# A four-layer graph network: narrower linear map and paired transposes in the L2 messages, attribute loads of L0 and L1 on two queues

## What was changed

In L0 and L1 SyncE now issues two of the four attribute loads of a unit and ScalarE the other two; each reads its two tile numbers with one call for both.

In the L2 messages:

- `R` and the weight columns are put in another order, so that the first 128 numbers of `R` feed only 64 output columns, the next 128 another 64 (32 of them vectors' third component, 32 the part that is multiplied with the direction), and the last 97 the 128 scalar columns. The three matmuls no longer accumulate into one another.
- The two products that spread one weight over three components become one instruction of 192 elements; a tile has three product instructions instead of four.
- The gathered rows lose the 64 repeated numbers (224 to 160); the two cyclic products that read them are each split into two instructions (256 and 128 elements).
- A transpose in the MLP takes two tiles at once (128 x 128 instead of 128 x 64), so the hidden rows of odd tiles lie in partitions 64 to 127; ScalarE applies silu in two instructions of 64 x 256 instead of one of 64 x 512; odd tiles have weights of their own with the bias row first.
- ScalarE copies the 64 scalar values into a new tile `VV` and 192 columns into `U`, and the values are stored from `VV`.

```diff
+        def load_half(engine, kind, g, m, h):
+            reached(engine, s["hid_ready"], g - RUN + 1)
+            engine.sem_inc(T["past"], 1)
+            _, tiles = nc.values_load_multi_w_load_instructions(T["unit_tile"][0:1, bass.ds(g * STREAMS + 2 * h, 2)], engines=[kind], min_val=0, max_val=S.tiles - 1)
+            for q, t in enumerate(tiles):
+                engine.dma_start(at[m][h * K:(h + 1) * K, q * P:(q + 1) * P],
+                                 attrT[bass.ds(t, 1), :, :].rearrange("o k e -> (o k) e")).then_inc(loaded[m], 16)
...
                 def load(g, i, m):
-                    reached(sp, s["hid_ready"], g - RUN + 1)
-                    sp.sem_inc(T["past"], 1)
-                    for j in range(STREAMS):
-                        t = sp.value_load(T["unit_tile"][0:1, bass.ds(g * STREAMS + j, 1)], min_val=0, max_val=S.tiles - 1)
-                        h, q = j // 2, j % 2
-                        sp.dma_start(at[m][h * K:(h + 1) * K, q * P:(q + 1) * P],
-                                     attrT[bass.ds(t, 1), :, :].rearrange("o k e -> (o k) e")).then_inc(loaded[m], 16)
+                    load_half(sp, mybir.EngineType.SP, g, m, 0)
...
+                for g in range(RUN):
+                    load_half(act, mybir.EngineType.Activation, g, g, 1)
                 for g in range(3):
                     hidden(g, g % 2)
                 with act.Fori(0, n // RUN - 1) as i:
                     for m in range(RUN):
                         g = i * RUN + m
+                        load_half(act, mybir.EngineType.Activation, g + RUN, m, 1)
                         hidden(g + 3, (m + 3) % 2)
                         index(g + RUN, i + 1, m)
...
-        parts = [(P, 0, 256), (P, 32, 256), (R_ - 2 * P + 1, 32, 256)]
+        parts = [(P, 0, 64), (P, 64, 128), (R_ - 2 * P + 1, 128, 256)]
...
-                    turned_v = c.mark(nc.vector.tensor_tensor(three(t2[:, :, :]), three(v[:, :, 2 * NV:5 * NV]), yb(1), ALU.mult))
+                    nc.vector.tensor_tensor(two(t2[:, :, 0:NV]), two(v[:, :, 2 * NV:3 * NV]), y2(1, 1), ALU.mult)
+                    turned_v = c.mark(nc.vector.tensor_tensor(two(t2[:, :, NV:3 * NV]), two(v[:, :, 0:2 * NV]), y2(2), ALU.mult))
...
-                    nc.vector.tensor_tensor(R[q][:, 160:256].rearrange("p (k c) -> p k c", c=NV), w[:, 160:192].unsqueeze(1).to_broadcast([P, 3, NV]),
-                                            dc[b][:, t, NV:4 * NV].rearrange("p (k c) -> p k c", c=NV), ALU.mult)
-                    yield
-                    nc.vector.tensor_tensor(R[q][:, 256:352].rearrange("p (k c) -> p k c", c=NV), w[:, 192:224].unsqueeze(1).to_broadcast([P, 3, NV]),
-                                            m[b][:, t, NS:FEAT].rearrange("p (k c) -> p k c", c=NV), ALU.mult).then_inc(s["r_ready"], 1)
+                    nc.vector.tensor_tensor(R[q][:, 0:192].rearrange("p (k m c) -> p m k c", m=2, c=NV), w[:, 160:224].rearrange("p (m c) -> p m c", c=NV).unsqueeze(2).to_broadcast([P, 2, 3, NV]),
+                                            m[b][:, t, NS:FEAT + 3 * NV].rearrange("p (m k c) -> p m k c", m=2, c=NV), ALU.mult).then_inc(s["r_ready"], 1)
...
-                    nc.scalar.activation(hT[n + n * b][0:H, :], TB[0:H, :], ACT.Silu, scale=gb[:, 2 * n:2 * n + 1], bias=gb[:, 2 * n + 1:2 * n + 2]).then_inc(s["hid_done"], 1)
+                    for r in range(2):
+                        rows = slice(r * H, (r + 1) * H)
+                        ins = nc.scalar.activation(hT[n + n * b][r][rows, :], TB[rows, 0:GE // 2], ACT.Silu, scale=gb[rows, 2 * n:2 * n + 1], bias=gb[rows, 2 * n + 1:2 * n + 2])
+                    ins.then_inc(s["hid_done"], 1)
...
-                    nc.scalar.activation(th[b][:, t, :], UB[q][:, 32:96], ACT.Tanh, scale=0.5)
-                    nc.scalar.activation(U[b][:, t, :], UB[q][:, 0:256], ACT.Copy).then_inc(s["u_copied"], 1)
+                    nc.scalar.activation(th[b][:, t, :], UB[q][:, 128:192], ACT.Tanh, scale=0.5)
+                    nc.scalar.activation(VV[b][:, t, 0:NS], UB[q][:, 192:256], ACT.Copy)
+                    nc.scalar.activation(U[b][:, t, :], UB[q][:, 0:192], ACT.Copy).then_inc(s["u_copied"], 1)
...
-                    for t in range(TG):
-                        ins = nc.tensor.transpose(TB[0:H, t * P:(t + 1) * P], xn[:, (1 - n) * TG + t, :], T["ident"][:, :])
+                    for t in range(0, TG, 2):
+                        slots = xn[:, (1 - n) * TG + t:(1 - n) * TG + t + 2, :].rearrange("p t h -> p (t h)")
+                        ins = nc.tensor.transpose(TB[:, t // 2 * P:(t // 2 + 1) * P], slots, T["ident"][:, :])
...
-                        ins = nc.tensor.matmul(UB[q][:, lo:hi], RT[q][0:n, k * P:(k + 1) * P], wl[0:n, k, lo:hi], start=(k == 0), stop=(k == 2))
+                        ins = nc.tensor.matmul(UB[q][:, lo:hi], RT[q][0:n, k * P:(k + 1) * P], wl[0:n, k, 0:hi - lo], start=True, stop=True)
```

More of the change, by code:

```diff
@@ L1155, in message_phase @@
         stored = [s["stored0"], s["stored1"]]
[L1156 to L1159, removed]
+        w1 = sb("w1", [H + 1, H])
+        w2, w3 = [sb("w2a", [H + 1, H]), sb("w2b", [P, H])], [sb("w3a", [H + 1, 224]), sb("w3b", [P, 224])]
+        wm = sb("wm", [P, 3])
+        gb = sb("gb", [P, 4])
+        wl = sb("wl", [P, 3, P])
         ls = sb("ls", [P, 3])
@@ L1165, in message_phase @@
         turned = [sb(f"turned{b}", [P, TG, 5]) for b in range(2)]
[L1166 to L1169, removed]
+        Gs = [sb(f"Gs{b}", [P, TG, FEAT]) for b in range(2)]
+        Gd = [sb(f"Gd{b}", [P, TG, FEAT]) for b in range(2)]
+        m = [sb(f"m{b}", [P, TG, FEAT + 4 * NV]) for b in range(2)]
         xn = sb("xn", [P, 2 * TG, H])
@@ L1172, in message_phase @@
         rstd, rad, tmp = sb("rstd", [P, 2 * TG]), sb("rad", [P, 2 * TG]), sb("tmp", [P, 2 * TG])
-        hT = [sb(f"hT{q}", [H + 1, GE]) for q in range(3)]
+        hT = [[sb(f"hT{q}a", [H + 1, GE // 2]), sb(f"hT{q}b", [P, GE // 2])] for q in range(3)]
         t1, t2, t3 = sb("t1", [P, TG, 3 * NV]), sb("t2", [P, TG, 3 * NV]), sb("t3", [P, TG, 3 * NV])
@@ L1177, in message_phase @@
         th = [sb(f"th{b}", [P, TG, H]) for b in range(2)]
-        U = [sb(f"U{b}", [P, TG, 256]) for b in range(2)]
+        U = [sb(f"U{b}", [P, TG, 192]) for b in range(2)]
+        VV = [sb(f"V{b}", [P, TG, FEAT]) for b in range(2)]
         sm = sb("sm", [P, TG, H])
@@ L1183, in message_phase @@
         UB = [T["bank"][6], T["bank"][7]]
-        loads = 9
-        parts = [(P, 0, 256), (P, 32, 256), (R_ - 2 * P + 1, 32, 256)]
+        loads = 12
+        parts = [(P, 0, 64), (P, 64, 128), (R_ - 2 * P + 1, 128, 256)]
         per = 2 * (13 + 7 + 5)
@@ L1223, in load_scalars @@
                     sp.dma_start(at[b][:, :], D["attr64"][:, bass.ds((i * 2 + b) * GE, GE)]).then_inc(at_loaded[b], 16)
-                for dst, src in ((w1, D["L2_rw1"]), (w2, D["L2_rw2"]), (w3, D["L2_rw3"]), (gb, D["L2_gb"]), (ls, D["L2_lin_scale"])):
+                for dst, src in ((w1, D["L2_rw1"]), (w2[0], D["L2_rw2"]), (w2[1], D["L2_rw2b"]), (w3[0], D["L2_rw3"]), (w3[1], D["L2_rw3b"]), (ls, D["L2_lin_scale"])):
                     sp.dma_start(dst[:, :], src).then_inc(s["w_loaded"], 16)
+                for h in range(2):
+                    sp.dma_start(gb[h * H:(h + 1) * H, :], D["L2_gb"]).then_inc(s["w_loaded"], 16)
                 for q in range(3):
@@ L1257, in _ @@
                 dve.wait_ge(s["w_loaded"], 16 * loads)
-                for n, w in enumerate((w1, w2)):
-                    nc.vector.reduce_sum(wm[:, n:n + 1], w[:, :], AX.X).then_inc(s["centred"], 1)
-                dve.wait_ge(s["centred"], 2)
+                nc.vector.memset(wm[:, :], 0.0).then_inc(s["centred"], 1)
+                dve.wait_ge(s["centred"], 1)
+                for n, w in enumerate((w1, w2[0], w2[1])):
+                    nc.vector.reduce_sum(wm[0:w.shape[0], n:n + 1], w[:, :], AX.X).then_inc(s["centred"], 1)
+                dve.wait_ge(s["centred"], 4)
                 nc.vector.tensor_scalar(wm[:, :], wm[:, :], 1.0 / H, None, ALU.mult).then_inc(s["centred"], 1)
-                dve.wait_ge(s["centred"], 3)
-                for n, w in enumerate((w1, w2)):
-                    nc.vector.tensor_scalar(w[:, :], w[:, :], wm[:, n:n + 1], None, ALU.subtract).then_inc(s["centred"], 1)
+                dve.wait_ge(s["centred"], 5)
+                for n, w in enumerate((w1, w2[0], w2[1])):
+                    nc.vector.tensor_scalar(w[:, :], w[:, :], wm[0:w.shape[0], n:n + 1], None, ALU.subtract).then_inc(s["centred"], 1)
                 for q in range(3):
@@ L1269, in _ @@
                 for q in range(3):
-                    nc.vector.memset(hT[q][H:H + 1, :], 1.0).then_inc(s["ones_ready"], 1)
+                    nc.vector.memset(hT[q][0][H:H + 1, :], 1.0).then_inc(s["ones_ready"], 1)
+                    nc.vector.memset(hT[q][1][0:H, :], 1.0).then_inc(s["ones_ready"], 1)
                 for q in range(2):
@@ L1295, in geometry, with two, y2 @@
```

(79 more changed lines are left out.)

## The program it belongs to

```python
# L0 (L1 is the same without the cross product, with 16 instead of 64 attributes)
hid = silu(edge_scalars @ fc_w1 * c); w = hid @ fc_w2 * c          # per edge
es, ev = h_s[edge_src], h_v[edge_src]
mid = products of w, es, ev and edge_attr                          # per edge
agg = segment_sum(mid, edge_dst)

# L2, per edge
ms = src_s[edge_src] + dst_s[edge_dst]
mv = src_v[edge_src] + dst_v[edge_dst]
h = silu(ln(edge_scalars @ rw1 + rb1)); h = silu(ln(h @ rw2 + rb2))
w1, w2, w3, w4, w5 = split(h @ rw3 + roff, [64, 128, 160, 192])
o0a = w1 * ms                         # 64
o0b = w4 * (einsum('eud,ed->eu', mv, Y1) / SQ3)      # 32
o1a = (w2 * ms)[:, :, None] * Y1[:, None, :]         # 64 x 3
o1b = w3[:, :, None] * mv                            # 32 x 3
o1c = w5[:, :, None] * (cross(mv, Y1) / SQ2)         # 32 x 3
ls = concat([o0a, o0b]) @ lin_ws + lin_bs            # 128
lv = einsum over channels of concat([o1a, o1b, o1c]) with lin_wv   # 32 x 3
alpha = ls[:, :64]; vs = ls[:, 64:]; vv = lv
```

## Baseline

| | |
|---|---|
| median of 3 runs | 11082.73 us (11078.56 to 11083.88) |
| the profiled execution | 11078.93 us, span 11077.2 us |
| busy share of the span | PE 61%, VectorE 61%, GpSimd 53%, PE weight loads 40%, ScalarE 28% |
| L0 from 500 to 1000 us: busy | PE 323 us, VectorE 302 us, GpSimd 308 us, ScalarE 37 us; granted clock 0.74 |
| L1 from 2500 to 3000 us: busy | PE 341 us, VectorE 276 us, GpSimd 333 us, ScalarE 42 us; granted clock 0.65 |
| L2 messages from 5000 to 5500 us: busy | PE 401 us, VectorE 430 us, GpSimd 303 us, ScalarE 217 us; granted clock 0.97 |

### One profiled run, no edit

The page is one execution under the profiler, slowest core; times in us unless marked ns, Lnnn a source line. Parts: engine busy times, 40 slices in busy tenths (PEclk is TensorE's granted clock), DMA queues, the critical chain, the costliest instruction groups (busy, mean ns, idle before and its releaser), DMA issues. The chain is left out here.

```text
span 11077.2 us, 193953 instructions
## 1 busy us (share of the span) xinstructions
PE 6723.7 (61%) x42486; PEld 4380.7 (40%) x42486; DVE 6737.7 (61%) x20836; ACT 3130.7 (28%) x10411; POOL 5879.5 (53%) x5392
## 2 busy tenths in 40 slices
PE   5666663666662377878787881122556666666664
PEld 2433432444442167777777770000222222222222
DVE  3566663455553378888888882444326666666664
ACT  1000001100000034444444440000115555555553
POOL 2666663466663056666656660000308888888883
PEclk6777776566665589999999995555557777777776
DMA  2444444233335433333333331344337878787886
GB/s 63 122 122 122 122 125 126 75 103 103 104 103 96 41 96 103 103 102 103 104 102 103 104 102 40 113 131 131 40 114 141 144 143 144 142 144 142 144 143 155
DMA packets 1104345, 1234.73 MB, mean 111 GB/s; under 512 B 336129, under 2 KB 914012, under 8 KB 1103910
## 3 DMA queue, kind: packets, MB, share of 16 engines
q0 software_dynamic: 341248, 698.20, 31.1%
q1 hardware_dynamic: 561638, 430.32, 13.9%
q10 hardware_dynamic: 201408, 105.67, 3.5%
HBM read 769.58 MB, written 467.24 MB: 112 GB/s over the span
## 5 line engine op out<-in xcount | busy, mean ns | idle before, releaser
L947 PE MATMUL psum<-L3e_prod,L3e_S 128*128 128x480 f32 x1616 | 1166.7, 842 | 931.3 <-ACT L3e_msg L909 886.7
L793 POOL DMA_INDIRECT agg<-L3e_msg,L3e_idx x808 | 1310.1, 1621 | 246.3 <-issue 215.2
L1252 POOL DMA_INDIRECT msg_Gs<-table_s,msg_mi x808 | 802.7, 993 | 1170.6 <-DMA msg_y<-direction 985.2
L547 POOL DMA_INDIRECT L0u_G<-table_short,L0u_mi x912 | 902.2, 989 | 705.2 <-ACT L0u_mi L630 373.0
L547 POOL DMA_INDIRECT L1u_G<-table_short,L1u_mi x912 | 872.5, 957 | 590.9 <-issue 260.7
L1512 PE MATMUL psum<-msg_wl,msg_RT 128*128 128x256 f32 (+2 forms) x4848 | 1137.4, 371 | 1.3 <-ACT msg_RT L1418 1.2
L784 POOL DMA_INDIRECT L3e_G<-table,L3e_mi x808 | 805.7, 997 | 519.9 <-DVE L3e_mi L815 271.3
L1253 POOL DMA_INDIRECT msg_Gd<-table_d,msg_mi x808 | 866.7, 1073 | 273.6 <-issue 273.6
L947 PEld LDWEIGHTS psum<-L3e_prod,L3e_S 128*128 128x128 f32 x1616 | 388.2, 273 | 1418.0 <-issue 1212.8
L1512 PEld LDWEIGHTS psum<-msg_wl,msg_RT 128*128 128x128 f32 (+1 forms) x4848 | 911.6, 197 | 71.0 <-ACT msg_RT L1418 12.6
L909 ACT ACTIVATE L3e_msg<-psum 128x480 f32<-128x480 f32 x808 | 457.5, 566 | 1131.6 <-DMA agg<-L3e_msg,L3e_idx 1111.3
(11 more groups left out here) (423 smaller groups left out, 16608.8 us busy)
## 6 DMA issues: line engine op xcount, KB each, us to landing
partial<-L0u_acc SPq DMA_DIRECT2D x228, 320.0 KB, 2.3
values<-msg_U ACTq DMA_DIRECT2D x202, 320.0 KB
L3e_row<-in_src_row SPq DMA_DIRECT2D x202, 256.0 KB
partial_count<-L1u_acc SPq DMA_DIRECT2D x228, 226.0 KB, 2.3
att_V<-values ACTq DMA_DIRECT2D x456, 80.0 KB, 1.9
att_V<-values SPq DMA_DIRECT2D x456, 80.0 KB, 1.9
L0u_at<-in_tile SPq DMA_DIRECT2D x912, 32.0 KB
msg_at<-in_attr SPq DMA_DIRECT2D x202, 130.0 KB
```

The source lines that it names most:

```text
L547: pool.indirect_dma_start(G[m][:, j, :], None, table, bass.IndirectOffsetOnAxis(mi[m][:, j:j + 1], 0)).then_inc(gathered[m], 16)
L793: pool.indirect_dma_start(agg[t], bass.IndirectOffsetOnAxis(idx[b][:, t:t + 1], 0), msg[t][:, :], None, compute_op=ALU.add).then_inc(added ...
L947: nc.tensor.matmul(AGG[t % 2][:, 0:msg_w], Sk[b][:, t, :], prod[t][:, :], start=True, stop=True).then_inc(s["agg_ready"], 1)
L1252: pool.indirect_dma_start(Gs[b][:, t, :], None, table_s, bass.IndirectOffsetOnAxis(mi[b][:, t:t + 1], 0)).then_inc(gathered[b], 16)
```

## On the chip

Change in run time: +0.54%.

| | before | after |
|---|---|---|
| median | 11082.73 us | 11139.19 us (11127.8 to 11156.4, 5 runs) |
| ratio | | 1.0054, 95% interval 1.004 to 1.0069 |
| profiled span | 11077.2 us | 11154.7 us |
| L0 loop, first to last gather | 1461.8 us | 1179.3 us |
| L1 loop, first to last gather (before: 2021.2 to 3326.7 us) | 1305.5 us | 1168.8 us |

The kernel became slower by 0.5%. Under that small number lie two large ones: L0 and L1 together gave back 419 us (282.5 + 136.7), and the message loop took 539 us more. The two spans differ by 77.5 us, so 42 us more (539 - 419 - 77.5) were saved outside the loops, 29 of them from the last gather of L1 to the first product of L2.

A forecast was written before the change was run, and what follows sets the result against it. SyncE's queue was to bound L0 and L1, VectorE the L2 messages. Savings of 240, 115 and 170 us from 11083 gave about 10,560 us, range 10,420 to 10,780 us.

The forecast's parts named there:

- L0 and L1 are bound by SyncE's queue: L0 and L1: SyncE's loads bind; shared, GpSimd limits, periods 5.4 and 5.25 us, saving 240 and 115 us.
- TensorE's clock might fall somewhat: L2 messages: TensorE idles more, its clock of 0.97 may fall, so 0.85 us counted of up to 1.05 us.
- worst case: ScalarE's held queue leaves L0 and L1 without gain; messages at half clock, matmuls limit; about 11,200 us; slower 0.02.
- A tile's linear map gets 0.5 us shorter: L2 messages: with 64, 64 and 128 columns, 0.5 us less per tile, so VectorE's 0.64 us wait vanishes.
- VectorE sets the period: L2 messages: VectorE sets the 13.6 us period; 202 groups at 0.85 us less save 170 us.
- VectorE saves 0.42 us a group: L2 messages: addition of 640 instead of 896 elements, 0.27 us less; fewer product instructions, about 0.15 us less.
- Shorter table rows in the preparation: Preparation: shorter table rows were to be worth a few us.

## Looking back

### Why the prediction was wrong

The main cause: in the L2 messages the change took so much work from TensorE that its granted clock fell from 0.97 to 0.55, that is, from the 2.4 GHz level nearly always to the 1.2 GHz level nearly always. The message loop grew from 2754 to 3294 us, 539 us more, which ate the 419 us that the L0 and L1 loops had gained. Six matmuls per group whose result nobody reads, added to the changed kernel, raised the clock to 0.79 and took 382 us off the loop; widening the first two matmuls of the linear map from 64 to 128 columns, all zeros, raised it to 0.83 and took 529 us off.

Point by point:

- **L0 and L1 are bound by SyncE's queue, and the shared loads move the limit to GpSimd's gathers.** Right. TensorE's wait for attributes went from 2.2 and 1.8 us a unit to nothing, and GpSimd gathered almost without a pause at 5.2 us a unit in L0 and 5.1 us in L1, a little under the forecast 5.4 and 5.25 us. Forecast were 240 and 115 us, measured 282 and 137 us. The shared loads alone made the kernel 10649 us, 434 us less than before. How much of it came from the second queue and how much from reading two tile numbers with one call stays open.
- **In the messages TensorE's clock might fall somewhat; 0.2 us a group was set aside for it.** This is the step that failed. The prediction named the fall to the half clock only as a condition of its worst case, 11,200 us, and gave slower 2 in 100. Measured was the half clock (0.55) without any delay by ScalarE in L0 or L1, and instead of costing 0.2 us it made a group 2.7 us longer. There were signs of it: the change took the linear map from 704 to 256 columns a tile and halved the number of transposes of the MLP, and the L0 stage of the profile before stood at a clock of only 0.74. No row of the kernel before told how far the clock would fall, but its price at the half clock could have been worked out along the chain of one group and given a chance of its own.
- **A tile's linear map gets 0.5 us shorter.** Right at the full clock: in the kernel with the six added matmuls the six records of one tile took 0.83 us there, against 1.35 us before. At the half clock they took 1.49 us, so what the change saved was lost again. With everything else on TensorE slowed too, the stretch from a group's last product to its squares went from 5.52 to 8.36 us.
- **VectorE sets the period, so what it saves counts.** Wrong. As the timelines of one group before and after show it, the period is a closed chain: squares, VectorE's norm, results and last product (7.90 us), then TensorE's turns, two linear maps, weights and layer up to the next squares (5.52 us), together the 13.42 us of that group. VectorE's addition of the gathered rows and its direction products run beside TensorE's part, and VectorE then still waits for the squares. When TensorE's part grew by 2.84 us, the group grew by 2.96 us, though VectorE had less to do. With the linear map and the transposes put back, and VectorE's narrower rows and merged products kept, the loop took 2749 us against 2754 us before, and VectorE's wait for the squares rose from 0.67 to 0.75 us a group. ScalarE's additional copy was still in it, so this run alone would not settle the point.
- **VectorE saves 0.42 us a group.** It saved 0.14 us. The addition fell by 0.26 us as forecast (1079 to 818 ns). But the addition that now writes its result with a stride of three numbers takes 690 ns instead of 559 ns, and the two split products add an instruction each; what these two cost was not separated.
- **Shorter table rows in the preparation are worth a few us.** Too small. From the last gather of L1 to the first product of L2 the kernel took 581 us before, 581 us with the shared loads alone and 552 us after, 29 us less.
- **Which part of the change costs the clock?** The forecast did not part them; both do. With the wide linear map alone put back the clock was 0.95 and the loop 2844 us; with the single transposes and the single silu alone put back, 0.69 and 2963 us; with both, 0.99 and 2749 us.

The busy share of the records did not show the trouble: at clock 0.55 TensorE was busy 896 of 1000 us, and with both parts put back, at 0.99, it was busy 782. The same matmuls take longer at the low clock, so in this pair the higher busy share went with the lower clock.

On this the Trainium skill, "TensorE: Matmul & The Clock Gate", Part 1 under "What's actually happening", says: "the default state is throttled, and activity releases the throttle." By that rule, less work for TensorE can cost the clock, and the kernel with six added matmuls a group agrees: added work took it from 0.55 to 0.79. The same section of the Trainium skill names two states, 1.2 and 2.4 GHz. The trace agrees: windows of 2 us of the changed kernel stand at 0.50 through whole stretches of full work and at 1.00 in others, and 0.55 is the mean over 1000 us. The section of the Trainium skill also says that the gate is set by how busy TensorE has been recently. If busy is taken as the busy time of the records, the trace does not agree: 8 us without a pause in them, from 5010 to 5018 us, passed at 0.50.

What stays open: why the clock stayed low through these 8 us is not shown, only that added work raised it. And with paired transposes and the wide linear map the loop was still 95 us longer than with single transposes, at a clock of 0.95 instead of 0.99. Part of it may be ScalarE, whose two activations of 64x256 take 0.56 us each where one of 64x512 took 0.78 us, ahead of the copy that the last linear map needs; the two shares were not separated. Nor does the clock alone order the kernels: with paired transposes the loop took 2764 us at 0.83 with 384 columns a tile in the linear map, and 2844 us at 0.95 with 704.

Next to nothing of the changes in the messages reached the loop: with both parts of TensorE's work put back the kernel is some 26 us faster (10623 us) than with the shared loads alone (10649 us), and the loop accounts for 3 us of that.

### What to carry to other kernels

Before work is taken off TensorE in a stage that runs at full clock, price the stage at the half clock along its chain as well, and give that case a chance of its own. A run that keeps the narrow form and adds matmuls or columns of no use tells whether the clock is the matter: if it gets faster, it is. Follow the chain of one period through all engines before calling the busiest one the limit: here an engine 86% busy was not. A queue that reads a register for each DMA (1.35 us from load to load here) can bound a stage; reading two numbers with one call and sharing the queue with an idle engine brought 434 us together, and are worth a try on their own.

### What was not expected of the hardware

- TensorE held the half clock for 8 us with no pause in its records, in a loop of fp32 matmuls of 64, 128 and 224 columns; the same loop with six more matmuls of 128 columns per group had a clock of 0.79.
- The same six matmul records of one tile's linear map (64, 64 and 128 columns) took 0.83 us where the granted clock was 1.00 and 1.49 us where it was 0.50.
- Adding 64 columns of zeros to two of three matmuls of a tile shortened the loop from 3294 to 2764 us.
- A VectorE addition of 384 numbers per partition took 559 ns with its result side by side and 690 ns with it at a stride of three numbers.
- One silu of 64x512 on ScalarE took 0.78 us, two of 64x256 took 1.13 us.
